# A wait for the landing of the last half's rows, behind the first gather of each half, in a graph layer with 830 row gathers

### What does this kernel compute?

```python
def _L0_gnn_ref(x, edge_index, edge_attr, W_edge, b_edge, eps, W1, b1, W2, b2):
    ea = edge_attr @ W_edge.T + b_edge
    src, dst = (edge_index[0], edge_index[1])
    msg = jax.nn.relu(x[src] + ea)
    aggr = jax.ops.segment_sum(msg, dst, num_segments=N_NODES)
    h = (1.0 + eps) * x + aggr
    h = jax.nn.relu(h @ W1.T + b1)
    return h @ W2.T + b2
...
    h = jnp.maximum(_layernorm(x, axis=-1), 0.0)
    x = x + _L0_gnn_ref(h, edge_index, edge_attr_96, ...)
```

### Which lines change?

Between the first and the second gather of each half from batch 1 on, POOL waits until all gathers of the half before it have landed (the last half of the batch before, for a batch's first half; nothing is awaited where that is batch 0).

```diff
+            def half_landed(c, i):
+                if i < 0:
+                    c, i = c - 1, len(halves[c - 1]) - 1
+                if c >= 1:
+                    s, t0, _ = halves[c][i]
+                    pool.wait_ge(gather_in[c % SLOTS][s][t0 // HALF_TILES], 16 * gathers_to[c][(s, t0)])
+
             for c in range(1, BATCHES):
                 for s, t0, t1 in halves[c]:
                     if c >= SLOTS:
                         pool.wait_ge(added, adds_to[c - SLOTS] + half_at[c - SLOTS][(s, t0)] + 1)
                     for t in range(t0, t1):
+                        if t == t0 + 1:
+                            half_landed(c, halves[c].index((s, t0, t1)) - 1)
                         gather(h_table, c, s, t)
```

### Where does the old version spend its time?

The page is one execution under the profiler, slowest core; times in us unless marked ns, Lnnn a source line. Parts: engine busy times, 40 slices in busy tenths (PEclk is TensorE's granted clock), DMA queues, the critical chain, the costliest instruction groups (busy, mean ns, idle before and its releaser), DMA issues.

```text
span 1104.6 us, 9982 instructions
## 1 busy us (share of the span) xinstructions
PE 619.5 (56%) x3518; PEld 585.6 (53%) x3518; DVE 306.2 (28%) x473; ACT 139.6 (13%) x265; POOL 785.5 (71%) x838
## 2 busy tenths in 40 slices
PE   1694655555654554555655555555555455554658
PEld 0494545555654554545555455545555455554547
DVE  6832222222222222232222222232222222222422
ACT  5420101000110100000110010100011010100112
POOL 4777777777777777777777777777777777777700
PEclk9777666666666666666666666666666666666669
DMA  9443333343333333344333333334333333336102
GB/s 246 141 114 76 76 76 75 78 98 86 75 76 76 76 76 75 76 92 93 77 77 76 76 75 76 75 80 97 85 76 76 75 76 75 75 70 152 40 13 79
DMA packets 36924, 93.35 MB, mean 85 GB/s; under 512 B 15461, under 2 KB 17961, under 8 KB 32939
## 3 DMA queue, kind: packets, MB, share of 16 engines
q0 software_dynamic: 26592, 40.85, 18.5%
q1 hardware_dynamic: 9495, 51.25, 17.6%
q10 hardware_dynamic: 788, 0.61, 0.2%
HBM read 87.85 MB, written 4.80 MB: 84 GB/s over the span
## 4 chain that ended last, share of the span: by engine, by line
POOL 65%; issue 22%; DMA 6%; PE 4%; DVE 2%; ACT 1%; DVEq 0%; SPq 0%; POOLq 0%
POOL gathered L247 65%; DMA gathered<-h_table,src_all 5%; PE edge_ps L418 2%; DMA x_all<-x_dram 1%; ACT h_all L295 1%; DVE msg L576 1%; PE prep_ps L406 1%; PE agg_ps L385 1%; DVE hidden L588 0%; PE agg_ps L406 0%; DVE stats L457 0%; PE const_ps L406 0%; DVEq L544 0%; POOLq L78 0%; SPq L210 0%
## 5 line engine op out<-in xcount | busy, mean ns | idle before, releaser
L247 POOL DMA_INDIRECT gathered<-h_table,src_all x810 | 764.7, 944 | 246.9 <-issue 242.3
L339 PE MATMUL edge_ps<-w_edge,edge_in 97*128 97x96 f32 x1660 | 301.3, 353 | 318.4 <-DVE msg L576 318.1
L339 PEld LDWEIGHTS edge_ps<-w_edge,edge_in 97*128 97x128 f32 x1660 | 279.0, 260 | 335.3 <-DVE msg L576 327.0
L385 PE MATMUL agg_ps<-select,msg 128*96 128x128 f32 x1660 | 279.4, 349 | 129.8 <-DVE acc L540 129.8
L385 PEld LDWEIGHTS agg_ps<-select,msg 128*96 128x96 f32 x1660 | 271.8, 226 | 138.3 <-DVE select L509 138.3
L576 DVE TENSOR_TENSOR msg<-edge_ps,gathered 128x480 f32<-128x480 f32 (+1 forms) x168 | 108.8, 651 | 668.6 <-DMA gathered<-h_table,src_all 655.9
L316 ACT ACTIVATE msg<-msg 128x480 f32<-128x480 f32 (+1 forms) x168 | 100.1, 598 | 896.3 <-DVE msg L576 896.3
L509 DVE TENSOR_TENSOR select<-const_ps,dst_rel 128x2560 f32<-128x2560 f32 (+2 forms) x43 | 120.3, 2797 | 6.8 <-issue 6.7
L247 POOL DMA_INDIRECT gathered<-x_dram,src_all x20 | 19.0, 952 | 17.4 <-DVE shift L451 10.7
L554 DVE TENSOR_SCALAR dst_rel<-dst_rel 128x20 f32<-128x20 f32 (+2 forms) x42 | 7.9, 188 | 68.9 <-issue 58.7
L540 DVE TENSOR_TENSOR acc<-acc,agg_ps 96x128 f32 x84 | 23.5, 279 | 10.4 <-issue 10.4
(11 more groups left out here) (61 smaller groups left out, 67.5 us busy)
## 6 DMA issues: line engine op xcount, KB each, us to landing
edge_in<-edge_t_dram SPq DMA_DIRECT2D x40, 960.0 KB, 6.7
gathered<-h_table,src_all POOLq DMA_INDIRECT x810, 2.5
x_all<-x_dram SPq DMA_DIRECT2D x5, 420.0 KB
h_table<-h_all SPq DMA_DIRECT2D x5, 420.0 KB
h_all<-x_dram SPq DMA_DIRECT2D x1, 2100.0 KB
out_dram<-h_all SPq DMA_DIRECT2D x10, 210.0 KB
edge_in<-edge_t_dram SPq DMA_DIRECT2D x1, 768.0 KB, 5.5
edge_in<-edge_t_dram SPq DMA_DIRECT2D x1, 672.0 KB, 5.1
```

Source lines behind the costliest of these rows:

```text
L247: nc.gpsimd.indirect_dma_start(out=gathered[c % SLOTS][:, at:at + D], out_offset=None, in_=table, in_offset=bass.IndirectOffsetOnAxis(ap=s ...
L339: mm = pe.matmul(edge_ps[s][t0 // HALF_TILES][:, (t - t0) * D:(t - t0 + 1) * D], edge_in[c % SLOTS][:, tile * EDGE_TILE:(tile + 1) * EDGE_ ...
L385: mm = pe.matmul(agg_ps[0:D, s * WINDOW:(s + 1) * WINDOW], msg[c % 2][:, tile * D:(tile + 1) * D], select[:, tile, :], start=(t == 0), sto ...
```

### How long did it take before?

| quantity | before |
|---|---|
| time, median of 3 runs | 1104.37 us (1103.19 to 1105.38) |
| the profiled execution's own time | 1106.41 us |
| its span | 1104.6 us |
| POOL busy | 785.5 us (71%) |
| POOL idle ahead of the gathers of L247 from the node table | 246.9 us, of it "issue" 242.3 us |
| PE busy | 619.5 us (56%) |
| DVE busy | 306.2 us (28%) |
| ACT busy | 139.6 us (13%) |
| DMA, mean rate | 85 GB/s |
| chain that ended last: POOL, issue, DMA | 65%, 22%, 6% |

### What did the forecast say?

The prediction took POOL's issue of gathers, every 1.25 us, as the bound. It summed 1104 + 21 (ordinary halves) + 144 to 174 (edge loads) = 1269 to 1299 us, and predicted 1275 us, range 1235 to 1300 us.

### Faster or slower?

Change in run time: +16.8%.

| quantity | before | after |
|---|---|---|
| time, median of 8 runs each | 1105.39 us (1103.19 to 1107.48) | 1290.93 us (1288.62 to 1293.06) |
| ratio | | 1.168 (95% interval 1.1665 to 1.1695) |
| the profiled execution's own time, and its span | 1106.41 us, 1104.6 us | 1289.12 us, 1287.3 us |

What follows compares the result with a forecast made beforehand.

Steps and rivals of the forecast that it cites:

- POOL's issue is the bound: Whole kernel: POOL starts gathers every 1.25 us without a break, so any time POOL is held adds to the end.
- an ordinary wait: Before a half's second gather, without an edge load: gather comes at 2.67 us instead of 2.50, 123 x 0.17 = 21 us.
- The resume of 0.27 us: After a wait is met: POOL's next gather starts 0.27 us after the work that released it.
- about 40 waits meet an edge load: Once a batch, the awaited gather follows the 960 KB load: 3.6 to 4.4 us each, 144 to 174 us in all.
- load and gather keep meeting: At the edge load: load and awaited gather both follow the landing of the batch's last half, so they should keep meeting.
- three gathers fewer beside the load: With POOL held at an edge load, fewer gathers share the DMA engines: landing up to 0.75 us sooner, 0.25 us each.
- the 4.36 us: POOL's hold at an edge load, from one landing: 6.59 + 0.27 - 2.50 us.
- the sum: Whole kernel: 1104 + 21 + 144 to 174 = 1269 to 1299 us.
- its lower part: Of 1269 to 1299 us, the lower part taken: last two loads smaller, resume perhaps under 0.27 us; forecast 1275 us.
- The way to the other side: At the edge load: load falls behind the awaited gather, landing returns to 2.4 us, wait met before POOL arrives; 1104 us.

### Why was the prediction right, and where its sizes were off?

The main cause: POOL's issue of gathers, back to back at 1.25 us, sets the time of the kernel before, and the change makes POOL stand still until rows have landed. Where the awaited gather goes out just behind the 960 KB load of edge features, which it does once a batch, its landing takes about 6 us instead of 2.5. With only the 41 waits for the first half of each batch, 38 of which stand behind such a load, the kernel took 1259.62 us against 1105.76, 154 of the 185.5 us; with the other 122 alone 1151.13 us. With every wait in place, but the load cut in two pieces that are done before the next awaited gather must land, it took 1165.94 us against 1107.14, and with the pieces but no wait 1106.92 us.

- **That POOL's issue is the bound, and every stop of POOL adds to the end: right.** The waits add 185.9 us of POOL idle time and the kernel is 185.5 us slower; over six changed kernels the two agree to about 1 us.
- **That an ordinary wait costs 0.17 us, 21 us in all: right in kind, too small.** The trace after gives 0.24 us each, 30 us over 122 waits. The step that failed is the landing time: it was put at 2.40 us by taking 0.08 us off the start of DVE's add at 2.48 us, while the trace has DVE's add start 0.02 us after the landing, so that this very gather had taken 2.46 us. The trace after shows ordinary awaited landings of 2.36 to 2.65 us, median 2.48, and POOL's gather 0.26 us behind each: 2.48 + 0.26 = 2.74 us where 2.50 us would have cost nothing. The resume of 0.27 us, read from a gather that DVE's work had released, was right to 0.01 us.
- **That about 40 waits meet an edge load and cost 3.6 to 4.4 us each: right.** There are 41 long ones (40 behind an edge load, one behind the reload of x), with a median of 4.12 us of idle, 3.82 beyond the usual 0.30, and 156 us in all, inside the forecast 144 to 174 us. The argument that load and gather keep meeting held: both follow the landing of the batch's last half, and medians put the gather 0.79 us behind the load after the change, and 0.56 us behind it before.
- **That three gathers fewer beside the load would bring the landing up to 0.75 us sooner: not borne out.** Where a load meets the gather, DVE's add starts 7.00 us behind the load's issue in the kernel before and 6.94 us after (medians), and the load's own landing has a median of 6.7 us in both. The landing goes with the load, not with the number of gathers in flight. The wait is shorter than the 4.36 us worked out from one landing of 6.59 us, because that landing lay above its kind (DVE's add starts 6.44 us after such a gather in the kernel before, median) and because the gather now goes out 0.2 us later behind the load. So the 3.82 us fell inside 3.6 to 4.4 us in part by luck: what had set the lower end didn't happen.
- **That the sum is 1269 to 1299 us: right; that its lower part was likelier: wrong.** The forecast was 1275 us and the kernel took 1290.93. One reason given was that the last two edge loads are smaller. But 0.4 us behind the last of them, issued at 1168.05 us, SyncE issues the reload of x (6250 rows of 384 bytes, 2344 KB), and POOL's longest wait lies there: 6.33 us of idle, and 2.33 us on the next. The other was that the resume may cost less; it cost 0.01 us less, and the ordinary waits came to 30 us, not 21.
- **The way to the other side, a load that falls behind the awaited gather, so that the wait is met in time: it did not happen by itself.** Issued on purpose behind the landing of the first half, the load left that half's gather at 2.52 us, but then met the next awaited one, and the kernel took 1200.80 us. The 1104 us named for this case also left out the ordinary waits, at the prediction's own price 21 us.

The Trainium skill, in "DMA: Bandwidth & Descriptors", section "Queues, rings and completion order", says that a DMA's semaphore increment "lands only after every earlier write from that SDMA engine, across its queues". By that rule a gather that shares its engines with an earlier load can't report before the load's writes are done there. The traces agree: in the kernel after, each of the 38 first-half gathers that met a load landed behind it, by 0.16 us or more. But this rule is not the main part of the delay, for it tells of the increment, and the gather's data is late too. The trace after also keeps the DMA packets. Counted in order, 16 packets of 3,072 bytes on q0 for each gather, a gather's first packet starts 1.64 us after POOL's instruction in an ordinary half and 4.28 us after it behind a load (medians), when 94 to 96 of the load's 96 packets have started. So 2.6 us of the 3.6 us by which the landing is late (6.07 against 2.48 us, medians) pass before the gather's own data moves. What makes the last 1.0 us, this rule or something else, is not shown.

### What carries over to other kernels?

A wait for data that the waiting engine doesn't use costs all of the landing that its own queued work doesn't cover. Price it with the worst landing at that place, and look in the timeline for a large DMA that another queue issues just ahead of the awaited one: here a quarter of the waits made five sixths of the loss. If such a wait can't be avoided, cut the large load into pieces that land before the next awaited transfer does; here that took back 127 of 185.5 us, and without the waits it changed nothing.

### What did the runs show of the hardware that was not expected?

A gather's landing keeps to the load ahead of it. DVE's add behind such a gather starts about 7 us after the load's issue (median 7.00, 6.94, 6.95 and 7.10 us in the kernel before, in the one after, in the one with only the 41 waits on first halves and in the one with only the other 122), whether POOL stood still or went on issuing. The gather's data packets wait as well: they start when the load's 96 packets have all or nearly all started, in the kernel after at 4.28 us from POOL's instruction instead of 1.64 us, and with a load of half the size at 2.35 us (medians). A gather issued when the load was more than halfway done, 3.94 us behind its issue, was still late: two of them took 3.36 and 4.22 us instead of 2.5, and over 39 batches DVE's add started 7.45 us behind the load's issue, where the load's own landing took 6.50 us (medians). There the first data packet starts at 1.81 us, almost on time, so most of that delay lies behind it; why was not tried.
